# The end of the last batch: order of the last products and adds, low parts waited for later, and one bias moved to GpSimd

**Trace summary.** One profiled execution on the slowest core, in us unless ns is written; L12 is line 12 of the kernel. 1 busy time (PEld: TensorE's weight loads), 2 busy tenths in 40 slices (PEclk: granted clock), 3 DMA queues, 4 the chain that ended last, 5 costly groups with the idle time before them and its releaser, 6 DMA issues.

```text
span 427.3 us, 6400 instructions
## 1 busy us (share of the span) xinstructions
PE 414.7 (97%) x2074; PEld 336.2 (79%) x2074; DVE 372.0 (87%) x735; ACT 335.1 (78%) x680; POOL 180.2 (42%) x193
## 2 busy tenths in 40 slices
PE   8989989989999999999999999999999999999996
PEld 8865876668868887798769886888779876988895
DVE  2988989998879899998989898989999898979555
ACT  1157978998699969998799969996999479956830
POOL 1446052617173554627281827345461518043011
PEclk9999999999999999999999999999999999999999
DMA  6992010001000001000200020000000000000011
GB/s 195 379 398 89 2 49 0 2 1 52 0 0 2 25 28 48 0 26 1 76 0 3 23 74 2 0 26 25 3 0 25 2 25 0 3 24 27 0 51 50
DMA packets 15971, 18.52 MB, mean 43 GB/s; under 512 B 1082, under 2 KB 13634, under 8 KB 15938
## 3 DMA queue, kind: packets, MB, share of 16 engines
q1 hardware_dynamic: 14538, 17.05, 11.3%
q10 hardware_dynamic: 1400, 1.07, 0.9%
HBM read 13.92 MB, written 4.19 MB: 42 GB/s over the span
## 4 chain that ended last, share of the span: by engine, by line
PE 74%; DVE 2%; POOL 1%; issue 1%; ACT 0%; DVEq 0%; POOLq 0%
PE pair L492 20%; PE pair L370 10%; PE pair L382 10%; PE pair L466 6%; PE pair L467 6%; PE pair L470 6%; PE pair L360 6%; PE pair L351 4%; PE pair L436 1%; PE pair L440 1%; PE pair L437 1%; PE pair L513 1%; PE pair L512 1%; PE pair L516 1%; POOL xs L1463 1%
## 5 line engine op out<-in xcount | busy, mean ns | idle before, releaser
L492 PE MATMUL pair<-wcv_sb,kk 128*128 128x256 f32 x448 | 100.5, 379 | 0.6 <-ACT kk L757 0.6
L492 PEld LDWEIGHTS pair<-wcv_sb,kk 128*128 128x128 f32 x448 | 83.9, 190 | 12.0 <-ACT kk L757 1.2
L466 PE MATMUL pair<-xck_hi,wck_hi 128*128 128x512 f32 x128 | 54.8, 428 | 0.0
L470 PE MATMUL pair<-xck_lo,wck_hi 128*128 128x512 f32 x128 | 50.7, 396 | 0.0
L467 PE MATMUL pair<-xck_hi,wck_lo 128*128 128x512 f32 x128 | 50.6, 395 | 0.0
L753 ACT ACTIVATE kk<-pair 128x512 f32<-128x512 f32 x64 | 36.3, 590 | 14.2 <-PE pair L470 14.1
L1423 POOL TENSOR_TENSOR x2b<-xs,bias_bc 128x512 f32<-128x512 f32 (+1 forms) x16 | 20.4, 1276 | 55.0 <-DVE xcr L1133 32.2
L757 ACT ACTIVATE kk<-kk 128x512 f32<-128x512 f32 x64 | 36.4, 623 | 0.0
L1423 POOL TENSOR_TENSOR x<-x,bias_bc 128x512 f32<-128x512 f32 x14 | 18.0, 1290 | 42.4 <-DVE xcr_lo L1181 22.3
L1463 POOL TENSOR_TENSOR xs<-x,xa 128x512 f32<-128x512 f32 x16 | 20.4, 1276 | 33.7 <-DVE xa L1114 33.7
L1449 POOL TENSOR_TENSOR xr<-xr,h 128x512 f32<-128x512 f32 x16 | 18.7, 1191 | 28.4 <-ACT xr L813 28.4
(11 more groups left out here) (181 smaller groups left out, 1132.7 us busy)
## 6 DMA issues: line engine op xcount, KB each, us to landing
x<-in_x_dram SPq DMA_DIRECT2D x8, 512.0 KB, 4.1
out_dram<-xs SPq DMA_DIRECT2D x15, 256.0 KB, 2.1
xt<-in_xt_dram SPq DMA_DIRECT2D x4, 512.0 KB, 7.9
work<-in_ffn_w_dram ACTq DMA_DIRECT2D x4, 256.0 KB, 4.9
work<-in_ffn_w_dram SPq DMA_DIRECT2D x4, 256.0 KB, 5.1
kk<-in_wck_dram SPq DMA_DIRECT2D x1, 1024.0 KB, 9.7
xs<-in_xt_dram SPq DMA_DIRECT2D x2, 512.0 KB, 11.8
wcv_sb<-in_wcv_dram SPq DMA_DIRECT2D x1, 1024.0 KB, 13.4
```

What stands on the lines that cost most here:

```text
L466: nc.tensor.matmul(key_bank(n), wck_hi[:, h, cols], xck_hi[:, h, :], start=h == 0, stop=False)
L470: last = nc.tensor.matmul(key_bank(n), wck_hi[:, h, cols], xck_lo[:, h, :], start=False, stop=h == CH - 1)
L492: last = nc.tensor.matmul(bank_of("kv", e, i)[:, t % TB * C:(t % TB + 1) * C], kk[:, n, tok:tok + P], wcv_sb[:, n, :], start=n == 0, stop= ...
```

**Starting point.**

| What | Value |
|---|---|
| Median of 3 runs | 429.35 us (428.96 to 429.48) |
| The profiled execution's own time | 429.45 us |
| Its span in the trace | 427.3 us |
| TensorE (PE) busy | 414.7 us, 97% |
| VectorE (DVE) busy | 372.0 us, 87% |
| ScalarE (ACT) busy | 335.1 us, 78% |
| GpSimd (POOL) busy | 180.2 us, 42% |
| Granted TensorE clock, mean | 0.999 |

**Computes.**

```python
def _L0_ffn_ref(x, W, b, ids, weights):
    Wsel = W[ids]
    bsel = b[ids]
    out = jnp.einsum('k,kod,bsd->bso', weights, Wsel, x)
    out = out + jnp.einsum('k,ko->o', weights, bsel)
    return out
...
    kv = jnp.einsum('bth,ch->btc', kk, Wcv)
    rkv = jax.nn.sigmoid(jnp.einsum('btc,oc->bto', xr, Wcr)) * kv
    return x + rkv
...
x = x + 0.5 * _L0_ffn_ref(_layernorm(x, axis=-1), ...)
x = x + _L0_attn_ref(_layernorm(x, axis=-1), ...)
x = x + 0.5 * _L0_ffn_ref(_layernorm(x, axis=-1), ...)
```

**Modification.** The first part's second product moves from between the two halves of the last tile's values to behind them. In the second products the high parts are waited for first, and the low parts only before the third pass. On VectorE the first part's add moves behind the last part's statistics. The last part's bias moves from VectorE to GpSimd.

```diff
-            def three_passes(dst, t, own_hi, own_lo, w_hi, w_lo):
+            def three_passes(dst, t, own_hi, own_lo, w_hi, w_lo, low=None):
...
                 for j, (own, other) in enumerate(passes):
+                    if low is not None and j == 2 * CH:
+                        pe.wait_ge(*low)
                     last = nc.tensor.matmul(dst, own, other, start=j == 0, stop=j == len(passes) - 1)
...
             def last_second(j):
-                pe.wait_ge(x2t_lo_done, 2 * LAST + j + 1)
+                pe.wait_ge(x2t_hi_done, 2 * LAST + j + 1)
                 p, i = LAST_Y2[j]
                 take(p, i, x3_done, 2 * LAST + j + 1)
                 for t in LAST_PARTS[j]:
-                    last = three_passes(by_tiles(last_bank(LAST_Y2, j), j)[:, t - LAST_PARTS[j][0], :], t, x2t_hi, x2t_lo, ffn_hi, ffn_lo)
+
+                    last = three_passes(by_tiles(last_bank(LAST_Y2, j), j)[:, t - LAST_PARTS[j][0], :], t, x2t_hi, x2t_lo, ffn_hi, ffn_lo,
+                                        low=(x2t_lo_done, 2 * LAST + j + 1))
...
             last_values(2, 3, range(HB // 2))
-            last_second(0)
             last_turn(1)
             last_values(2, 3, range(HB // 2, HB))
+            last_second(0)
+            last_turn(2)
             last_second(1)
-            last_turn(2)
             last_second(2)
...
-            def last_bias(j):
-                nc.vector.tensor_tensor(some_tiles(x2b, j), some_tiles(xs[LAST % XS], j),
-                                        bias_bc[:, :].rearrange("p (a c) -> p a c", a=1).broadcast_to([P, len(LAST_PARTS[j]), C]), ALU.add).then_inc(x2b_parts[j], 1)
...
             last_sum(1)
             last_stats(1)
-            last_add(0)
             last_rest(1)
             last_sum(2)
             last_stats(2)
+            last_add(0)
             last_rest(2)
             last_add(1)
-            last_bias(2)
             last_add(2)
...
             for j in range(len(LAST_PARTS)):
-                if j < BANKS:
-                    pool.wait_ge(x2_done, 2 * LAST + j + 1)
-                    pool.wait_ge(x3_done, 2 * (LAST - 1) + 2)
-                    add_bias(some_tiles(x2b, j), some_tiles(xs[LAST % XS], j), len(LAST_PARTS[j]), x2b_parts[j])
+                pool.wait_ge(x2_done, 2 * LAST + j + 1)
+                pool.wait_ge(x3_done, 2 * (LAST - 1) + 2)
+                add_bias(some_tiles(x2b, j), some_tiles(xs[LAST % XS], j), len(LAST_PARTS[j]), x2b_parts[j])
```

**After the run.** Change in run time: -0.27%.

The changed kernel takes 428.39 us in the median of 22 runs (427.49 to 429.84), beside 429.50 us for the kernel before in 22 runs (428.96 to 431.55). The ratio is 0.9973, with a 95% interval of 0.9963 to 0.9982: 1.1 us, 0.27%, faster. The profiled execution took 428.37 us, and its span is 426.2 us (427.3 before).

What follows compares the result with a forecast made beforehand. The prediction took one chain, from the last tile's value matmuls to the store, to decide the end. An earlier low part (about 0.6 us) and four fewer matmuls behind it start the last add 1.1 us earlier: 429.35 - 1.1 = 428.25 us, range 427.9 to 428.7.

Steps and rivals of the forecast that it cites:

- The 1.42 us of matmuls go out of the way of the last sum.: TensorE: first part's second product moves behind the last tile's values, so the last sum ends near 420.64 instead of 422.06.
- 0.2 us go back because the 12 matmuls now stand in front of the last turn.: TensorE: the matmuls run until about 421.0, where the turn could have started at 420.77; 0.2 us of gain lost.
- The low part waits for the first part's add, and advances by about 0.6 us.: VectorE: the add, 0.88 us, runs to 422.4 first; low part ends near 422.85 instead of 423.5, about 0.6 us earlier.
- Only two of six matmuls are left behind the low part, 0.5 us.: TensorE's last product: with four fewer matmuls at 0.12 us, first matmul to last add takes 0.63 us instead of 1.11.
- The bias on GpSimd fits under this.: GpSimd: the last part's bias fits under the last chain, whose last add starts near 423.55 instead of 424.64.
- The second part's add, behind the low part, just clears the way for the last one.: VectorE: this add, 0.48 us, ends near 423.4, just ahead of the last add near 423.55.
- the way to a slower end that was named: VectorE's piled-up queue holds the last add, giving back 1.1 us, and stores 0.4 us more: 429.75 us; slower has chance 0.04.
- The first part's add in front of the low part costs the low part 0.6 us.: VectorE: the add, 0.88 us from about 421.5 to 422.4, stands ahead of the low part, which does not follow at once.
- Stores close together as the way to a slower end.: Program end: three stores issued within 1.7 us instead of 4.6 us hold each other, some 0.4 us more in the slower case.

Runs made afterwards that it cites:

- the adds in a row: The changed kernel with the last part's low part moved ahead of the first part's add on VectorE; ratio to the kernel before 0.9997 (0.9984 to 1.0010).

**Why the prediction was right, and which term was off.**

The main cause of the measured gain of 1.1 us is that the last tile's chain starts earlier. The first part's second product, 12 matmuls that this chain does not need, no longer stands in front of the last tile's values on TensorE, and its add, which has to wait for them, no longer stands in front of the last tile's sum on VectorE. The last sum starts 1.41 us earlier, counted from the first part's sum (6.69 us behind it instead of 8.10); of this, 0.79 us are left when the low part starts, and the split wait adds 0.48 us. Together the last add starts 1.27 us earlier (10.31 instead of 11.58 us). The forecast was a gain of 1.1 us, to 428.25 us; measured were 1.1 us, to 428.39 us, with the kernel before at 429.50 us where the forecast started from 429.35 us. Run again, the gain was only 0.4 us in the medians (ratio 0.9983, beside 0.9973), with the last add again 1.27 us earlier in the trace.

- *The 1.42 us of matmuls go out of the way of the last sum.* Right in mechanism and size: 1.41 us. It needs both queues. With TensorE's order alone moved, the last sum started 1.24 us later than before instead of earlier, and the kernel was slower (ratio 1.0049, 1.0031 to 1.0067): VectorE sat 2.83 us at the first part's add, with the last sum behind it. The prediction took both moves as one and did not price what either is worth alone. VectorE's order alone was not run; in the kernel before VectorE idled 0.32 us in front of the last sum, waiting for TensorE, so by that trace its order alone could not have started the sum earlier.
- *0.2 us go back because the 12 matmuls now stand in front of the last turn.* The turn did begin when the queue let it, but this is not on the chain any more: the high part was ready at 421.87 us and lay 0.48 us before VectorE took it up. The 0.2 us were rightly left out of the later steps of the forecast. The prediction does not mention that the change also moves the last turn ahead of the second part's product, six matmuls of 0.12 us; behind them, by our estimate from these times, the high part would have been ready near 422.6 us, after the 422.35 us at which VectorE took it up. No run moved this turn alone.
- *The low part waits for the first part's add, and advances by about 0.6 us.* The wait is there as forecast, but the term was sized too small: the advance measured 0.79 us (9.20 us behind the first part's sum instead of 9.99). The low part ended near 422.68 us in the time of the kernel before (422.77 less the 0.09 us by which this trace starts its end later), not near 422.85. Half of this is the two-tile add, which the forecast counted with the 0.88 us of its row, though start to start it takes 0.79 us; the rest is rounding in the steps. With the old wait for the low part before the first matmul put back, so that only the orders and the bias differed from before, the last add was 0.80 us earlier.
- *Only two of six matmuls are left behind the low part, 0.5 us.* Right: from the first matmul behind the low part to the add it is 0.64 us instead of 1.11, and with the old wait put back the last add came 0.47 us later. Put alone into the kernel before, the split wait gave 0.35 us, since VectorE's bias then held the last add.
- *The bias on GpSimd fits under this.* Right, and it is a small term: with the bias back on VectorE the last add was 0.12 us later, of 0.41 us of work, as VectorE idles 0.30 us there.
- *The second part's add, behind the low part, just clears the way for the last one.* It cleared it with 0.30 us to spare: the last add waited for TensorE and not for VectorE's queue. So the way to a slower end that was named, a queue that holds the last add, did not come about.
- *The first part's add in front of the low part costs the low part 0.6 us.* It did (1.41 us at the last sum, 0.79 us at the low part), but that does not mean as much at the last add. With the low part put in front of this add, the low part started 0.46 us earlier and the last add only 0.05 us: VectorE then idled its 0.30 us in front of the low part, waiting for ScalarE's copy, instead of in front of the last add, and the stores ended the program later.
- *Stores close together as the way to a slower end.* The forecast's sum had no term for them, and they cost something: from the last add to the end it is 2.74 and 2.97 us in two runs of the changed kernel, 2.66 before. The last store took 1.8 and 2.0 us from issue to landing, 1.7 us before. With the first part's add moved further back, so that all three stores were issued within 1.2 us, it was 3.41 us, of which 0.44 us are the late issue of the last store. The Trainium skill (Perfetto Trace Analysis, "DMA Instruction — HWDGE (DVE, Sync)") says that an issue's row does not hold the movement of the data, and that the signal of a transfer waits for its write to be confirmed. With the first the trace agrees, with a row of 0.35 us and 1.7 us from issue to landing for the last store before; no run here shows the second.

The last add started 0.18 us earlier than forecast; the end behind it took 0.08 to 0.31 us longer than before. That the two errors cancelled, and the total came out at 1.1 us, is luck. What stays open is why a store is issued later than its add ends when it follows another closely. For the second store it is 0.42 us late with the adds in a row, and 0.09 to 0.11 us in the four other traces with both orders changed; for the third it was read in one trace. None of it was tested by itself.

**What to carry to other kernels.**

When a block of work is moved back in one engine's queue, look where its consumer stands in the next engine's queue, because what is behind the consumer waits with it. With TensorE's move alone this kernel lost 1.9 us at its last add, 0.62 us of it with a lower clock; with both moves and a split wait it gained 1.27 us. At the end of a program, look where the last engine still idles: an earlier result moves the last instruction only if that idle time goes away. Here the low part came 0.46 us earlier and the last add 0.05 us, because 0.30 us of idle time had only moved. Results that leave early let their stores leave early: it was 2.74 and 2.97 us from the last add to the end in the changed kernel, and 3.41 us with the adds in a row (one trace). To forecast a full queue, take the start to start times of its instructions, not the lengths of their rows. For a gain of a few tenths of a per cent, compare traces from a point just ahead of the change, because the median carries what happens elsewhere.

**What the runs showed of the hardware.**

A pause of 2.3 us on TensorE at the end of the program (422.7 to 425.0 us, with TensorE's order moved alone) was followed by a granted clock of 0.50, that is 1.2 instead of 2.4 GHz, from 425.4 us on: matmuls of 256 columns then started 0.21 us apart instead of 0.12, and from the first matmul of the last product to its add it was 1.73 us instead of 1.11. In the kernel before, pauses of 0.32 and 0.93 us around the last turn left the clock at 1.00 up to the last product, and in the changed kernel TensorE never paused longer than 0.16 us between the last turn and the last product.

Stores that follow each other closely are issued later and land later. A 128 KB store was issued no sooner than 0.79 us after the 256 KB store ahead of it, in each of the five traces where they came close together (422.46 and 423.25 us in the changed kernel, 424.51 and 425.30 us with the low part in front of the add; 0.79 us also in the second run of the changed kernel and with the bias back on VectorE, 0.80 us with the old wait). This second store took 2.0 to 2.4 us to land in these traces, and 1.7 us in the three where it came over 3 us behind the first.

VectorE's rows overlap: a scaled add of 128x256 float32 is shown with 0.48 us, but four in a row started 0.39 or 0.40 us apart.
